# Second attention, second half of the tokens: the spare matmuls of batches 3 to 7 left out

## The chip, the cores and the metric

The kernel runs on all 8 cores of one Trainium2 chip. Each core computes one of the 8 sequences (256 tokens of 128 channels) on its own; no core waits for another. The time is that of the device in microseconds, from the start to the end of the slowest core. A core has TensorE (PE: matmuls, with weight loads that run beside them), VectorE (DVE), ScalarE (ACT), GpSimd (POOL) and DMA queues; each engine works through its own instructions in order and meets the others by semaphores.

## The reference, cut to what matters

Two layers, each an attention and a mixture of experts. The change lies in the attention of the second layer, 16 heads of 8 channels in 4 groups over 256 tokens:

```python
def _L1_attn_ref(X, W_q, W_k, W_v, W_o):
    Xr = rope(X)
    Q, K, V = ...                      # 16 query heads, 4 groups of keys and values, 8 channels
    scores = jnp.einsum('bghsd,bgtd->bghst', Q, K) / jnp.sqrt(jnp.float32(D_K))
    attn = jax.nn.softmax(scores + mask, axis=-1)
    out = jnp.einsum('bghst,bgtd->bghsd', attn, V)
    return out.reshape(b, s, D_MODEL) @ W_o.T
...
x = x + ga * _L1_attn_ref(h, ...)
h = _layernorm(x, axis=-1) * (1 + cb) + sb
x = x + gb * _L1_ffn_ref(h, ...)       # 4 layers of 4 experts, two of them weighted per token
```

## The kernel before

The 256 tokens of a core are two halves of 128 queries. Half 0 of the second attention sees 128 keys and half 1 sees 256. The scores of half 1 are made in 8 batches (`a1.NB[1]` is 8), each of two heads by 256 keys, which is one PSUM bank of 512 columns. A batch goes through five steps, here with the lines that the profile shows:

- scores, `pe_scores`, L1005: two matmuls over 24 rows (3 copies of 8 channels) and 256 columns on PE.
- mask and row minimum, `dve_mask`, L1019: two operations on DVE, which read PSUM and write `masked` (2 places).
- exponentials, `act_exps`, L1029: two operations on ACT, which write `probs` (4 places).
- turn, `pe_turn`, L1044: four transposes of 128x128 on PE; then `act_turned`, L1051, copies the bank to `turned` on ACT (for the last batch DVE does, L1058).
- product with the values, `pe_heads`, L1077: 8 matmuls of 32 columns by 128 for each key block, for two batches at a time, which the trace shows as 16.

Everything is ordered by hand. PE runs a loop over `n` from 0 to 10: step `n` issues the scores of batch `n + 1`, three spare matmuls, a piece of something else, the turn of batch `n - 2`, and at even `n` from 4 on the product of batches `n - 4` and `n - 3`. The piece of something else is, at `n` = 0, 1, 2, the end of half 0 (L1108, L1123, L1132), at `n` = 3 the transpose with which half 0 enters the second mixture of experts (`pe_enter`, L1225), and at `n` = 8 the turn of its normalised state (`e1.pe_turn`, L1262). At `n` = 9 the first matmuls of an expert follow (`e1.pe_up`, L1314), at `n` = 10 the last product. The other two engines follow orders of their own: ACT issues the exponentials of batch `n` and then the copy of batch `n - 2`; DVE issues the mask of batch `n`, and behind those of batches 3, 4, 6 and 7 steps of the norm of the entering half (L1150 to L1162, with a root and a product on POOL).

A spare matmul is a 128x128 float32 matmul of a tile of zeros with itself, into a bank that holds nothing. It waits for no semaphore and nobody waits for it:

```python
def keep_warm(pe, k, times, bank=None):
    for _ in range(times):
        pe.matmul((k.spare_ps if bank is None else bank)[:, 0:P], k.spare, k.spare, start=True, stop=True)
```

The trace shows each float32 matmul of 128 columns as two records, so three spare matmuls stand as "x6", and a transpose as one record. Waits that hold a step: `pe_scores` of batch n waits for the mask of batch n - 2; the mask of batch n for the exponentials of n - 2; `pe_turn` of n for the exponentials of n and the copy of n - 2; `pe_heads` for the copies of its two batches.

Of the kernel before, what the change touches and what calls it, by code (L numbers as in the profile page):

```python
# [133 lines left out]
# [5 lines that stand above are left out]
# [1319 lines left out]
def build(nc, k):  # L1458
# [20 lines left out]
    setup, a0, e0, a1, e1 = Setup(k), Attention0(k, norms), Experts0(k, norms), Attention1(k, norms), Experts1(k)  # L1479
# [399 lines left out]
    def _(pe):  # L1879
# [152 lines left out]
        for n in range(a1.NB[1] + 3):  # L2032
            if n + 1 < a1.NB[1]:
                a1.pe_scores(pe, 1, n + 1)
            if n < a1.NB[1]:
                keep_warm(pe, k, 3, b[0] if n else b[5])
            if n == 0:
                a1.pe_back(pe, 0, 0)
            if n == 1:
                a1.pe_turn_o(pe, 0)  # L2040
            if n == 2:
                a1.pe_out(pe, 0)
            if n == 3:
                e1.pe_enter(pe, a1, 0)
            if n == a1.NB[1]:
                e1.pe_turn(pe, 0)
            if 0 <= n - 2 < a1.NB[1]:
                a1.pe_turn(pe, 1, n - 2)
            if n == a1.NB[1] + 1:
                e1.pe_up(pe, 0)  # L2050
                pe.wait_ge(e1.x_kept, 1)
                a1.pe_back(pe, 1, 0)
                e1.pe_logits(pe, 0)
            if n >= 4 and n % 2 == 0:
                a1.pe_heads(pe, 1, n - 3)
# [133 lines left out]
```

How the kernel before makes its waits and increments, by code:

```python
def since(eng, sem, value):  # L94
    if value > 0:
        eng.wait_ge(sem, value)
# [69 lines left out]
    def dve_center(self, dve, at, src, dst):  # L166
        dve.wait_ge(self.sums, 3 * at + 1)
        dve.tensor_tensor(dst, src, self.bank(at)[:, 0:P], ALU.subtract).then_inc(self.steps, 1)
# [1 line left out]
    def dve_square(self, dve, at, dst):  # L170
        dve.wait_ge(self.steps, 5 * at + 1)
        dve.tensor_tensor(self.squares, dst, dst, ALU.mult).then_inc(self.steps, 1)
# [1 line left out]
    def pe_var(self, pe, at):  # L174
        pe.wait_ge(self.steps, 5 * at + 2)
        pe.matmul(self.bank(at)[:, P:P + 1], self.squares, self.k.mean_mat[:, 0:1], start=True, stop=True)\
          .then_inc(self.sums, 1)
# [1 line left out]
    def dve_eps(self, dve, at):  # L179
        dve.wait_ge(self.sums, 3 * at + 2)
        since(dve, self.rooted, at)
        dve.tensor_scalar(self.plus_eps, self.bank(at)[:, P:P + 1], EPS, None, ALU.add).then_inc(self.steps, 1)
# [1 line left out]
    def pool_root(self, pool, at):  # L184
        pool.wait_ge(self.steps, 5 * at + 3)
        pool.tensor_tensor(self.rstd, self.plus_eps, self.k.neg_half, ALU.pow).then_inc(self.rooted, 1)
# [1 line left out]
    def pe_wide(self, pe, at):  # L188
        pe.wait_ge(self.rooted, at + 1)
        widen(pe, self.k, self.bank(at)[:, 2 * P:3 * P], self.rstd).then_inc(self.sums, 1)
# [1 line left out]
    def dve_scale(self, dve, at, dst):  # L192
        dve.wait_ge(self.sums, 3 * at + 3)
        dve.tensor_tensor(dst, dst, self.bank(at)[:, 2 * P:3 * P], ALU.mult).then_inc(self.steps, 1)
# [188 lines left out]
    def act_distances(self, act):  # L383
        act.wait_ge(self.k.pool_set, 2)
        for n in range(2):
```

## Time and profile before

| | |
|---|---|
| time, median of 3 runs | 238.08 us (237.58 to 238.31) |
| the profiled execution | 240.51 us |
| span of its slowest core, core 4 | 238.7 us |
| spans of the other cores | 234.3 to 236.0 us |
| mean granted clock of the cores | 0.991 to 1.000 |
| busy on core 4 | PE 219.5 us (92%), DVE 158.0 (66%), ACT 110.6 (46%), POOL 67.1 (28%) |
| spare matmuls (L138) on core 4 | 96 records, 17.1 us busy, from 1.0 to 165.1 us |
| share of PE in the chain that ended last | 80%, of it L138 6% |

The span runs from the first to the last instruction of a core; 1.8 us of the profiled execution lie around it. The second attention's half 1 lies from about 150 to 170 us on core 4. The experts behind it (L1314 and L1340) take the rest. Lengths of matmuls overlap, since they are pipelined: what one costs is read from start to start.

### The profile page before, as it was taken

The page shows a single profiled execution, that of the slowest core. Times are in us where ns is not written, and L with a number is a line of the kernel's source. Part 1 is how long each engine was busy: PE and PEld are TensorE (multiplying, and loading weights), DVE is VectorE, ACT ScalarE, POOL GpSimd, SP SyncE. Part 2 cuts the span into 40 slices and gives each one's busy share as a digit, 9 for nine tenths or more (in the row PEclk, how much of TensorE's full clock was granted, in tenths as well). Part 3 has the DMA queues.
Part 4 walks back from the last instruction along what each step waited for, and adds up shares of the span by engine and source line. Part 5 has one row for each costly group of instructions (what it writes and reads, how often), then busy time and mean ns, then how long its engine had stood idle before and what let it go on. Part 6 is the DMA issues. An engine that isn't in the chain of part 4 may idle for free.

```text
span 238.7 us, 5289 instructions; the slowest of 8 cores (234.3 to 238.7 us)
## 1 busy us (share of the span) xinstructions
PE 219.5 (92%) x1887; PEld 192.2 (81%) x1887; DVE 158.0 (66%) x619; ACT 110.6 (46%) x289; POOL 67.1 (28%) x109
## 2 busy tenths in 40 slices
PE   8998988699898987899999989999969999999994
PEld 7987945464686666899999978888768999999994
DVE  2387576367846689647787754573657687777874
ACT  6522233248622492202125554576451566655662
POOL 4578333001520622203010000021314154523540
PEclk9999999999999999999999999999997999999999
DMA  6869999400600069996000013000000000000000
GB/s 178 181 155 203 203 310 340 149 0 4 246 0 1 3 217 296 318 321 258 0 4 0 3 33 143 4 1 0 3 0 0 3 1 3 1 3 1 3 11 11
DMA packets 8361, 21.56 MB, mean 90 GB/s; under 512 B 1712, under 2 KB 6064, under 8 KB 7696
## 3 DMA queue, kind: packets, MB, share of 16 engines
q1 hardware_dynamic: 7616, 20.31, 28.7%
q10 hardware_dynamic: 720, 0.92, 1.6%
q8 instruction: 15, 0.25, 0.4%
q14 instruction: 10, 0.08, 0.1%
HBM read 18.21 MB, written 0.13 MB: 77 GB/s over the span
## 4 chain that ended last, share of the span: by engine, by line
PE 80%; DVE 11%; ACT 3%; issue 3%; POOL 1%; DVEq 0%
PE bank L1314 12%; PE bank L1340 12%; PE bank L821 8%; PE bank L592 7%; PE bank L138 6%; PE bank L608 4%; PE bank L853 4%; PE bank L454 3%; PE bank L499 3%; PE bank L1077 3%; PE bank L1005 2%; PE bank L727 2%; PE bank L564 2%; PE bank L1044 2%; PE bank L741 2%
## 5 line engine op out<-in xcount | busy, mean ns | idle before, releaser
L1324 ACT ACTIVATE scores<-bank,pars 128x128 f32<-128x128 f32 x128 | 36.4, 370 | 27.5 <-PE bank L1314 27.5
L1340 PE MATMUL bank<-e_w,scores 128*128 128x128 f32 x256 | 34.4, 279 | 2.5 <-DVE scores L1368 2.2
L1314 PE MATMUL bank<-scores,e_w 128*128 128x128 f32 x256 | 35.3, 283 | 0.0
L1340 PEld LDWEIGHTS bank<-e_w,scores 128*128 128x128 f32 x256 | 31.5, 194 | 3.1 <-issue 2.6
L1314 PEld LDWEIGHTS bank<-scores,e_w 128*128 128x128 f32 x256 | 32.1, 197 | 0.2 <-issue 0.2
L821 PE MATMUL bank<-qk,e_w 128*128 128x128 f32 (+1 forms) x192 | 26.0, 278 | 0.0
L821 PEld LDWEIGHTS bank<-qk,e_w 128*128 128x128 f32 (+1 forms) x192 | 22.9, 182 | 0.7 <-issue 0.3
L592 PE MATMUL bank<-e_w,mlp_w 128*128 128x256 f32 (+4 forms) x88 | 20.7, 357 | 3.0 <-DVE e_w L579 1.6
L830 ACT ACTIVATE rope_parts<-bank 128x256 f32<-128x256 f32 (+1 forms) x24 | 9.1, 381 | 28.9 <-PE bank L821 24.1
L592 PEld LDWEIGHTS bank<-e_w,mlp_w 128*128 128x128 f32 x88 | 14.1, 189 | 8.1 <-ACT e_w L574 5.4
L574 ACT ACTIVATE e_w<-bank 64x256 f32<-64x256 f32 (+4 forms) x22 | 7.4, 338 | 28.2 <-PE bank L564 28.2
L138 PE MATMUL bank<-spare 128*128 128x128 f32 x96 | 17.1, 322 | 1.0 <-DVE spare L1656 1.0
L186 POOL TENSOR_TENSOR rstd<-var_plus_eps,neg_half 128x1 f32<-128x1 f32 x6 | 3.3, 551 | 47.8 <-DVE var_plus_eps L182 47.8
L1268 POOL TENSOR_SCALAR scores<-scores,pars 128x128 f32<-128x128 f32 x24 | 10.8, 456 | 21.0 <-DVE scores L1275 21.0
L138 PEld LDWEIGHTS bank<-spare 128*128 128x128 f32 x96 | 14.3, 223 | 2.5 <-DVE spare L1656 1.0
L662 POOL TENSOR_TENSOR logits_probs<-logits_probs,inv_row_sum 128x256 f32<-128x256 f32 (+5 forms) x8 | 7.9, 994 | 28.3 <-DVE inv_row_sum L669 28.3
L579 DVE COPY e_w<-bank 64x256 f32<-64x256 f32 (+4 forms) x22 | 8.3, 379 | 10.1 <-PE bank L564 9.7
L1368 DVE SCALAR_TENSOR_TENSOR scores<-bank,r_comb,scores 128x128 f32<-128x128 f32 x30 | 10.5, 349 | 6.3 <-PE bank L1340 5.9
L1029 ACT ACTIVATE logits_probs<-logits_probs 128x128 f32<-128x128 f32 (+1 forms) x32 | 12.3, 445 | 4.5 <-DVE logits_probs L1019 4.4
L600 ACT ACTIVATE hidden<-bank,cols 128x512 f32<-128x512 f32 (+4 forms) x22 | 13.1, 595 | 1.4 <-PE bank L592 1.4
L608 PE MATMUL bank<-hidden,mlp_w 128*64 128x256 f32 (+4 forms) x88 | 12.6, 366 | 0.8 <-ACT hidden L600 0.8
L838 DVE SCALAR_TENSOR_TENSOR rope_parts<-rope_parts,bank 128x256 f32<-128x256 f32 (+1 forms) x24 | 9.9, 414 | 4.9 <-ACT rope_parts L830 4.9
(183 smaller groups left out, 429.4 us busy)
## 6 DMA issues: line engine op xcount, KB each, us to landing
e_w<-in_e_w SPq DMA_DIRECT2D x4, 2048.0 KB, 19.7
e_w<-in_e_w SPq DMA_DIRECT2D x4, 960.0 KB, 11.7
e_w<-kerple_shifted SPq DMA_DIRECT2D x2, 1024.0 KB, 11.7
e_w<-in_w_qk SPq DMA_DIRECT2D x4, 256.0 KB, 6.0
e_w<-in_b_rows SPq DMA_DIRECT2D x1, 1024.0 KB, 5.0
a_w<-in_a_w SPq DMA_DIRECT2D x1, 849.0 KB, 6.5
e_w<-kerple_shifted SPq DMA_DIRECT2D x2, 256.0 KB, 3.8
w_v_o<-in_w_v SPq DMA_DIRECT2D x1, 512.0 KB, 14.8
```

The lines of the kernel that those rows point to most:

```text
L138: pe.matmul((k.spare_ps if bank is None else bank)[:, 0:P], k.spare, k.spare, start=True, stop=True)
L592: mm = pe.matmul(side_by_side(self.hid_ps[n % 2][:, a * w:a * w + w], STEPS[n]), weights, step_columns(values, STEPS[n]), start=True, stop ...
L600: act.activation(self.hid[:, n % 2, 0:2 * w], self.hid_ps[n % 2][:, 0:2 * w], ACT.Gelu, bias=self.cols[:, 3:4])\
L608: mm = pe.matmul(self.step_ps(n)[64 * half:64 * half + 64, 0:w], self.w2, self.hid[:, n % 2, half * w:half * w + w], start=False, stop=Tru ...
L821: mm = pe.matmul(self.up_place(h, u)[:, j, a, :], self.w[:, e, c0:c0 + n], self.xe[:, e, :], start=True, stop=True)
L838: dve.scalar_tensor_tensor(self.linear[0:n, at % 2], self.tanh[0:n, at % 2], 1.0, a[:, :, 0, :], ALU.add, ALU.mult)\
L1029: op = act.activation(self.probs[:, at % self.SLOTS, cols], self.masked[:, at % self.MASKED, cols], ACT.Exp, scale=-1.0, bias=self.low[:, ...
L1268: return eng.tensor_scalar(self.xe[:, g % self.XS, :], src, self.par(l, e), self.par(l, E1 + e), ALU.mult, ALU.add)
L1314: mm = pe.matmul(self.h_ps[g % self.UPS][:, P * fc:P * fc + P], self.w[:, i // HALVES, e, P * fc:P * fc + P], self.xe[:, g % self.XS, :], ...
L1324: op = act.activation(self.hid[:, g % self.HS, fc, :], self.h_ps[g % self.UPS][:, P * fc:P * fc + P], ACT.Gelu, bias=self.par(i // HALVES, ...
L1340: mm = pe.matmul(self.y_ps[g % 2][:, 0:P], self.hid[:, g % self.HS, fc, :], self.w[:, i // HALVES, e, F1 + P * fc:F1 + P * fc + P], start= ...
L1368: dve.scalar_tensor_tensor(dst, y, comb, self.acc, ALU.mult, ALU.add).then_inc(self.tw_done, 1)
```

## The change

The spare matmuls of the loop are issued at `n` = 0, 1 and 2 alone. Those of `n` = 3 to 7 go: 5 times 3 matmuls. Nothing is added, and no wait changes.

```diff
         for n in range(a1.NB[1] + 3):
             if n + 1 < a1.NB[1]:
                 a1.pe_scores(pe, 1, n + 1)
-            if n < a1.NB[1]:
+            if n < 3:
                 keep_warm(pe, k, 3, b[0] if n else b[5])
```

The first place is PE's order at `n` = 3 and 4, from the scores of batch 4. Before:

```order
L1005 MATMUL bank<-a_k,a_q 128x256 x2
L138 MATMUL bank<-spare 128x128 x3
L1225 MATMUL bank<-cols,x 128x128
L1044 MATMUL bank<-cols,logits_probs 128x128 x4
L1005 MATMUL bank<-a_k,a_q 128x256 x2
L138 MATMUL bank<-spare 128x128 x3
L1044 MATMUL bank<-cols,logits_probs 128x128 x4
L1077 MATMUL bank<-qk,logits_probs 32x128 x8
```

The same place in the changed kernel:

```order
L1005 MATMUL bank<-a_k,a_q 128x256 x2
L1225 MATMUL bank<-cols,x 128x128
L1044 MATMUL bank<-cols,logits_probs 128x128 x4
L1005 MATMUL bank<-a_k,a_q 128x256 x2
L1044 MATMUL bank<-cols,logits_probs 128x128 x4
L1077 MATMUL bank<-qk,logits_probs 32x128 x8
```

The turns, the entering transpose and the product keep their order and close up. The second place is PE's order at `n` = 6 to 8, from the turn of batch 4. Before:

```order
L1044 MATMUL bank<-cols,logits_probs 128x128 x4
L1077 MATMUL bank<-qk,logits_probs 32x128 x8
L138 MATMUL bank<-spare 128x128 x3
L1044 MATMUL bank<-cols,logits_probs 128x128 x4
L1262 MATMUL bank<-cols,scores 128x128
L1044 MATMUL bank<-cols,logits_probs 128x128 x4
L1077 MATMUL bank<-qk,logits_probs 32x128 x8
```

In the changed kernel:

```order
L1044 MATMUL bank<-cols,logits_probs 128x128 x4
L1077 MATMUL bank<-qk,logits_probs 32x128 x8
L1044 MATMUL bank<-cols,logits_probs 128x128 x4
L1262 MATMUL bank<-cols,scores 128x128
L1044 MATMUL bank<-cols,logits_probs 128x128 x4
L1077 MATMUL bank<-qk,logits_probs 32x128 x8
```

The turn of batch 5 follows the product of batches 2 and 3 at once. The orders of DVE, ACT, POOL and the DMA queues are the same in both kernels.

## Rows read from the trace of the kernel before

**Rows 1.** All cores: span of each, and its mean granted TensorE clock
```profile
core 2: 235.3 us, clock 0.991
...
core 4: 238.7 us, clock 0.992
core 5: 235.6 us, clock 1.000
```

**Rows 2.** Chain that ended last, core 4, 155 to 167 us: start, us, what
```profile
by line: PE bank L138 36.0%; PE bank L1044 22.0%; PE bank L1077 20.9%; PE bank L1005 14.3%; ACT qk L1051 5.1%; PE bank L1132 0.9%; PE bank L1225 0.9%; issue 0.6%
...
155.52 0.43 PE bank L1005 x2
155.95 0.86 PE bank L138 x6
...
164.54 0.86 PE bank L138 x6
...
165.88 0.61 ACT qk L1051
...
166.53 0.52 PE bank L1077 x5
```

**Rows 3.** TensorE in order of time, core 4: start, length, line, tiles, count
```profile
155.45 0.50 PE L1005 MATMUL bank<-a_k,a_q 24*128 24x256 f32 x2
155.88 0.94 PE L138 MATMUL bank<-spare 128*128 128x128 f32 x6
156.65 0.27 PE L1225 MATMUL bank<-cols,x 128*128 128x128 f32 x1
...
158.49 0.60 PE L1044 MATMUL bank<-cols,logits_probs 128*128 128x128 f32 x4
159.02 1.07 PE L1077 MATMUL bank<-qk,logits_probs 128*32 128x128 f32 x16
160.02 0.50 PE L1005 MATMUL bank<-a_k,a_q 24*128 24x256 f32 x2
...
165.25 0.60 PE L1044 MATMUL bank<-cols,logits_probs 128*128 128x128 f32 x4
```

**Rows 4.** ScalarE in order of time, core 4
```profile
158.48 0.91 ACT L1029 ACTIVATE logits_probs<-logits_probs 128x256 f32<-128x256 f32 x2 [0.48 <-DVE logits_probs L1019]
159.29 0.57 ACT L1051 ACTIVATE qk<-bank 128x512 f32<-128x512 f32 x1
159.77 0.90 ACT L1029 ACTIVATE logits_probs<-logits_probs 128x256 f32<-128x256 f32 x2
...
165.88 0.60 ACT L1051 ACTIVATE qk<-bank 128x512 f32<-128x512 f32 x1 [0.91 <-PE bank L1044]
```

**Rows 5.** VectorE in order of time, core 4
```profile
157.66 0.42 DVE L1019 CUSTOM_DVE_ANT_0 logits_probs<-bank,a_w 128x256 f32<-128x256 f32 x1
158.01 0.08 DVE L1019 DVE_READ_ACCUMULATOR2_ANT logits_probs<- 128x1 f32 x1
...
160.56 0.42 DVE L1019 CUSTOM_DVE_ANT_0 logits_probs<-bank,a_w 128x256 f32<-128x256 f32 x1 [0.90 <-issue]
...
165.99 0.41 DVE L1268 TENSOR_SCALAR scores<-bank,pars 128x128 f32<-128x128 f32 x1 [2.67 <-PE bank L1262]
```

**Rows 6.** Busy time by stretch: first line core 4, second core 2
```profile
165.25:168.00 2.75, 2.61 (x31) 2.17 (x30) 0.96 (x3) 2.09 (x4) 1.29 (x3) 1.00 0.00 0
...
176.50:179.90 3.40, 3.30 (x15) 3.33 (x16) 2.17 (x12) 0.00 (x0) 0.86 (x3) 0.50 0.00 0
```

**Rows 7.** TensorE in order of time, core 2, behind the attention
```profile
174.96 1.13 PE L1340 MATMUL bank<-e_w,scores 128*128 128x128 f32 x8 [1.82 <-DVE scores L1368]
...
181.64 1.16 PE L1340 MATMUL bank<-e_w,scores 128*128 128x128 f32 x8 [0.34 <-ACT scores L1324]
```

**Rows 8.** TensorE in order of time, core 5, behind the attention
```profile
176.86 1.13 PE L1340 MATMUL bank<-e_w,scores 128*128 128x128 f32 x8 [1.83 <-DVE scores L1368]
...
181.98 1.16 PE L1340 MATMUL bank<-e_w,scores 128*128 128x128 f32 x8 [0.34 <-ACT scores L1324]
```

## The prediction, made before the changed kernel was run

> **What bounds the kernel now.** First the spans of the cores. Core 4 ends last, at 238.7 us; core 5 shows 235.6 and core 2 235.3 [rows 1]. Core 4 is an outlier of this one execution, which took 240.51 us, 2.43 above the median of 238.08. So I work out a difference from the trace and take it off the median; taken off the profiled execution it gives the matching figure.
>
> Then the chain that ended last, through the second attention's half 1 on core 4, 155 to 167 us. The reader is to see in its summary line that it is nearly all PE, and that 36.0% of this piece is L138, the spare matmuls [rows 2]. PE goes from the scores of a batch (0.43) into three spare matmuls (0.86) and on, five times from 155.95 to 164.54, and only at 165.88 does the chain touch another engine, ACT's copy of batch 5, for which the product at 166.53 waits [rows 2]. So here the filling is on the path: a matmul nobody waits for still holds up what is queued behind it, and PE has no idle time in which it could hide.
>
> Last, the order of time on PE, ACT and DVE, for what each step costs when nothing is in its way, and so for what is late next once the filling is gone.
>
> **What is removed.** From the first spare matmul (155.88) to what follows it (156.65) are 0.77 us; the chain's 0.86 counts ends of pipelined matmuls and is a little too much [rows 2, 3]. Five times 0.77 is **3.85 us**, the most that the edit itself can take from PE's queue. Nothing is added; no DMA, wait or queue is moved.
>
> **What is late next.** I follow the first steps. At `n` = 3 the entering transpose stands behind the spare matmuls and would start 0.77 earlier. DVE's statistics wait for it, and the mask of batch 4 stands behind them, at 157.66 [rows 3, 5]; so that mask, and the exponentials of batch 4 that it releases 0.82 later (158.48) [rows 4, 5], also start 0.77 earlier, at 157.71.
>
> From there three engines race to the product at 166.53.
>
> - ACT. The exponentials of a batch occupy it 0.81 (158.48 to 159.29), a copy 0.48 (159.29 to 159.77) [rows 4]. From the start of exponentials 4 to that of copy 5 it has 4 exponentials and 3 copies: 4 x 0.81 + 3 x 0.48 = 4.68. Before, this stretch takes 165.88 - 158.48 = 7.40 [rows 4], because the copies wait for turns that stand behind filling on PE. So ACT alone gives back 7.40 - 4.68 = 2.72.
> - PE. Its own work from the scores of batch 4 (155.45) to that product is, by starts: scores 0.43, a turn in front of another kind of matmul 0.53 (158.49 to 159.02), a product 1.00 (159.02 to 160.02) [rows 3]; for a single transpose I take 0.11, an estimate from a turn's four records. Four scores (batches 4 to 7), turns 1, 2, 3, 4 and 6 at 0.53, turn 5, which a transpose follows, at 0.43, two products and the two single transposes: 1.72 + 2.65 + 0.43 + 2.00 + 0.22 = 7.02. PE gets to the product at 162.47, or about 162.65 with a short wait for the copy of batch 1 in front of the first product (that copy depends on ACT's exponentials of batch 3, which don't move).
> - ACT's copy 5 starts at 157.71 + 4.68 = 162.39, and the product can start 0.65 later (165.88 to 166.53 in the chain [rows 2]), at **163.04**.
> - DVE. A mask is two operations 0.35 apart [rows 5], so 0.70, under ACT's 1.29 for a batch. The loop from a score (160.02) over its mask (160.56) [rows 3, 5] and 0.82 to the exponentials takes 1.36 for two batches in flight. Not a bound.
>
> So ACT takes over, with PE some 0.4 us ahead of it: the product starts at 163.04 instead of 166.53, **3.49 us** earlier, of the 3.85 removed. PE is the nearest rival for the bound. A turn right behind scores is a pair that the trace does not show there; if each such place costs 0.1 more, as a turn in front of another kind costs 0.1 more than in front of a transpose, PE is 0.4 to 0.5 later, equal to ACT, the entering transpose is 0.1 later too, and 3.3 us remain. If copies and exponentials were released still earlier, 3.85 is the end. I take 3.45.
>
> **Behind it.** All that follows on PE is queued behind this product: the turn of batch 7, the experts, the last product, half 0's and half 1's entry. These hang on one another by latencies (a turn takes 0.63 from its start at 165.25 to ACT's copy at 165.88 [rows 3, 4]) and move together; the weights that they need are issued and landed before the attention. I cost that at nothing given back. The nearest cover is that of the entering norm, whose last step feeds the transpose at L1262. Before, DVE waited 2.67 us for that transpose with nothing else to do [rows 5], so its input was ready some 2.4 early. In the changed kernel PE gets there 3.4 to 3.7 earlier, and the input only about 1.7: the mask of batch 6 moves from 160.56 to 159.2 with its scores (160.02 - 1.35, behind one filling removed at `n` = 3, one at `n` = 4, less the short wait), and the statistics, mask 7 and the last step queue behind it. Some 0.4 us of cover are left. If it fails, PE waits there, up to the 0.4 that it would wait for ACT anyway, and beyond that one for one.
>
> **The clock.** The filling may have been what kept TensorE at its full clock. The clock does fall once in this trace, behind the attention: on core 2 to 0.50 in 176.5 to 179.9, that is 1.2 of 2.4 GHz, after PE had idled 1.82 for DVE [rows 6, 7]. The granted clock stands third from the end of such a row. The price is read off by comparing core 2 with core 5, whose clock is 1.000: from one L1340 to a later one 181.64 - 174.96 = 6.68 against 181.98 - 176.86 = 5.12, so **1.56 us** for one fall [rows 7, 8]. Against a fall inside the attention: in 165.25 to 168.00 on core 4, behind the last spare matmul, PE ran nothing but transposes and products of 32 columns, with a short wait, and was granted 1.00 [rows 6]. But that stretch is 2.75 us, and the changed kernel makes it about 9 us.
>
> The Trainium skill, in "TensorE: Matmul & The Clock Gate", section "Part 4: PE-mode transpose", says that transposes do not count as PE being busy in the way that gives the full clock. By that rule the changed stretch, with a third of PE's time in transposes, would be at risk; the stretch of 2.75 us speaks against it, though weakly.
>
> **The rivals.**
>
> 1. As forecast: 3.3 to 3.85 us gained, 234.2 to 234.8. Chance 0.60.
> 2. One fall of the clock more, in the thinned stretch or on a core that ends late and had none before: 238.08 - 3.45 + 1.56 = 236.2. For it: core 2 and core 4 fell once (0.991, 0.992) and core 5 did not (1.000) [rows 1], in the same program, so it hangs on little. Against: PE stays occupied about nine tenths of the stretch. Chance 0.18.
> 3. ACT does not hold its pace back to back, or a release between engines is longer than where queues had slack: half of the gain, 236.3. Every place of this is shown once in the rows, so 0.08.
> 4. Nothing gained, 238.1: the filling was in front of a wait that ends when it ends. Against it speaks that PE shows no wait from 155.5 to 165.9 [rows 2]. Chance 0.06.
> 5. Slower: the clock falls at the last spare matmul and stays low until an expert's matmuls raise it. PE's 7.0 us up to the product, and the product and turn behind it (1.5), would take twice as long: + 8.5, less the 0.4 that PE waits anyway, less 3.45, which gives 242.7. It decides, slower against faster, once PE spends more than 3.45 + 0.4 = about 3.9 us of this work at half the clock. Chance 0.08.
>
> The rule of the Trainium skill named above, in "TensorE: Matmul & The Clock Gate", would bring case 5 about.
>
> **How the numbers follow.** The likeliest is the first, 238.08 - 3.45 = **234.6 us** (237.1 for an execution like the profiled one, core 4's span 235.2). Its own range is 234.2 to 234.8, and with the scatter of the runs (237.58 to 238.31) 233.9 to 235.0. Case 2 and 3 pull the upper end to 236.7; what lies outside is cases 4 and 5, 0.14, and a little. Range 233.8 to 236.8. A difference under 0.3% (0.7 us) can't be told from none in this kernel. Faster by more than that: cases 1 to 3, 0.86. Within it: 0.06. Slower: 0.08.
>
> **What would show it.** L138 with 66 records instead of 96. On core 4 or its like, from exponentials 4 to copy 5 some 4.7 us, ACT without a wait for PE in between, and PE waiting about 0.4 for ACT ahead of the product of batches 4 and 5. From that product to the end the same length as before. The granted clock 1.00 up to the idle time behind the attention. The prediction is wrong if the clock shows half speed in the stretch, if ACT has gaps there while PE is busy, or if the gain at the product is lost again before the end.

## The result, and the profile after

The changed kernel takes **235.19 us** (median of 6 runs, 234.21 to 235.23), against 238.32 for the kernel before on the same chip (6 runs): a ratio of 0.9867, with a 95% interval of 0.9846 to 0.9888, so 3.2 us less (2.7 to 3.7). One of the six runs of the kernel before took 271.05 us, in a slower state in which some cores show a lower clock; the ratios here and below leave such runs out, the medians do not. The profiled execution took 234.21 us, its slowest core 232.3.

The page of the profiled execution, with the row of the granted clock, and then its group of the spare matmuls, now 66 records (behind the count: busy us, mean ns of one, idle before them):

```profile
span 232.3 us, 5229 instructions; the slowest of 8 cores (230.9 to 232.3 us)
...
PE 214.4 (92%) x1857; PEld 186.9 (80%) x1857; DVE 157.7 (68%) x619; ACT 110.0 (47%) x289; POOL 66.9 (29%) x109
...
PEclk9999999999999999999999999999999999999999
```

```profile
L138 PE MATMUL bank<-spare 128*128 128x128 f32 x66 | 12.4, 336 | 1.0 <-DVE spare L1656 1.0
```

All cores, span and mean granted clock, which answer to [rows 1]:

```profile
core 0: 231.9 us, clock 0.991
core 1: 230.9 us, clock 0.993
...
core 4: 232.3 us, clock 0.985
...
core 6: 232.3 us, clock 0.998
```

Where the time went is best seen with fixed marks in the program, because the cores reach the second attention up to some us apart. I take, on each core, the start of half 0's last product (147.24 on core 6 after), of the exponentials of batches 0, 3 and 4 of half 1, of ACT's copy 5, and of the first matmul of L1314 (163.18). Differences between starts, in us, equal to within 0.02 on all cores as long as the clock stays up (the last three rows give ranges over the cores):

```
                        before   after
half 0's product -> exps 0   2.99    2.99
exps 0 -> exps 3          4.55    4.55
exps 3 -> exps 4          2.26    1.54   (-0.72)
exps 4 -> copy 5          7.41    4.71   (-2.70)
copy 5 -> first L1314     2.14    2.15
half 0's product -> first L1314   19.35   15.93   (-3.42)
first L1314 -> end, clock up      69.14 to 69.18   69.16 to 69.19
first L1314 -> end, one fall      70.7 to 70.8   70.7 to 70.8   (cores 2, 3, 4 before; 0, 3, 5, 7 after)
first L1314 -> end, a fall twice as long    -    71.59   (core 4)
```

So 3.42 us are gone from the attention on every core, and the rest has the same length where the clock does the same. TensorE in order of time, core 6 after, which answers to [rows 3]:

```profile
154.01 0.50 PE L1005 MATMUL bank<-a_k,a_q 24*128 24x256 f32 x2
154.44 0.33 PE L1225 MATMUL bank<-cols,x 128*128 128x128 f32 x1
154.61 0.60 PE L1044 MATMUL bank<-cols,logits_probs 128*128 128x128 f32 x4
155.14 0.50 PE L1005 MATMUL bank<-a_k,a_q 24*128 24x256 f32 x2
155.57 0.66 PE L1044 MATMUL bank<-cols,logits_probs 128*128 128x128 f32 x4
156.31 1.07 PE L1077 MATMUL bank<-qk,logits_probs 128*32 128x128 f32 x16
157.31 0.50 PE L1005 MATMUL bank<-a_k,a_q 24*128 24x256 f32 x2
157.74 0.66 PE L1044 MATMUL bank<-cols,logits_probs 128*128 128x128 f32 x4
158.32 0.50 PE L1005 MATMUL bank<-a_k,a_q 24*128 24x256 f32 x2
158.75 0.66 PE L1044 MATMUL bank<-cols,logits_probs 128*128 128x128 f32 x4
159.34 1.07 PE L1077 MATMUL bank<-qk,logits_probs 128*32 128x128 f32 x16
160.34 0.66 PE L1044 MATMUL bank<-cols,logits_probs 128*128 128x128 f32 x4
160.83 0.27 PE L1262 MATMUL bank<-cols,scores 128*128 128x128 f32 x1
160.94 0.60 PE L1044 MATMUL bank<-cols,logits_probs 128*128 128x128 f32 x4
161.68 1.07 PE L1077 MATMUL bank<-qk,logits_probs 128*32 128x128 f32 x16
```

The reader is to see that from 156.31 to 160.94 each group starts before the one ahead of it has ended (156.31 + 1.07 = 157.38, and the next starts at 157.31): PE has no gap. And ACT, same core, which answers to [rows 4], in brackets what it waited for:

```profile
156.32 0.91 ACT L1029 ACTIVATE logits_probs<-logits_probs 128x256 f32<-128x256 f32 x2 [0.16 <-DVE logits_probs L1019]
157.14 0.57 ACT L1051 ACTIVATE qk<-bank 128x512 f32<-128x512 f32 x1
...
160.20 0.90 ACT L1029 ACTIVATE logits_probs<-logits_probs 128x256 f32<-128x256 f32 x2
161.03 0.60 ACT L1051 ACTIVATE qk<-bank 128x512 f32<-128x512 f32 x1
```

ACT waits once, 0.16, ahead of exponentials 4, and for nothing that its rows show up to copy 5. So both engines are full here. DVE's wait for the transpose at L1262, which answers to [rows 5]:

```profile
161.14 0.41 DVE L1268 TENSOR_SCALAR scores<-bank,pars 128x128 f32<-128x128 f32 x1 [0.87 <-PE bank L1262]
```

The summary of the chain over 150 to 165 us, core 6, goes the same way: L138, at 13.8%, is down to the three groups of `n` = 0 to 2, and ACT's exponentials have come in.

```profile
by line: ACT logits_probs L1029 18.7%; PE bank L138 13.8%; PE bank L1077 10.1%; issue 9.8%; PE bank L1005 8.9%; ACT qk L1051 8.1%; PE bank L1044 6.9%; PE bank L1314 6.0%; DVE logits_probs L1019 5.1%; PE bank L1108 4.4%; DVE token_stats L115
```

The clock by stretch: core 6 from 155 to 165, then core 4 behind the attention (PE, PEld, DVE, ACT, POOL busy, and behind them the granted clock):

```profile
155.00:165.00 10.00, 9.77 (x103) 7.84 (x103) 6.99 (x37) 9.17 (x21) 3.31 (x7) 1.00 0.00 0
```

```profile
168.90:172.30 3.40, 1.57 (x13) 1.27 (x12) 2.70 (x10) 0.75 (x3) 0.55 (x2) 1.00 0.00 0
172.30:175.70 3.40, 3.00 (x14) 2.93 (x14) 2.20 (x10) 0.00 (x0) 0.53 (x2) 0.50 0.00 0
175.70:179.10 3.40, 3.40 (x18) 3.40 (x17) 2.93 (x14) 1.51 (x6) 2.77 (x5) 0.50 0.00 0
```

From the turn at 153.48 to the first L1314 at 163.18 core 6 runs nothing but scores, transposes and products of 32 columns, at 1.00, and no core's clock falls there. Behind the attention PE waits for DVE, and there core 4 runs at 1.2 of 2.4 GHz for 6.8 us.

### The profile page after: what moved, and what is told of

It is laid out like the page before. It is cut to its first block, busy times and chain, and to the rows that moved or that the text cites. A ratio compares the mean times of both kernels' runs of the same rounds, so it can differ in the third digit from the quotient of the medians.

```text
span 232.3 us, 5229 instructions; the slowest of 8 cores (230.9 to 232.3 us)
## 1 busy us (share of the span) xinstructions
PE 214.4 (92%) x1857; PEld 186.9 (80%) x1857; DVE 157.7 (68%) x619; ACT 110.0 (47%) x289; POOL 66.9 (29%) x109
## 4 chain that ended last, share of the span: by engine, by line
PE 77%; DVE 12%; ACT 5%; issue 3%; POOL 2%; DVEq 0%; ACTq 0%
PE bank L1314 12%; PE bank L1340 12%; PE bank L821 8%; PE bank L592 7%; PE bank L138 4%; PE bank L608 4%; PE bank L853 4%; PE bank L454 3%; PE bank L499 3%; PE bank L727 2%; PE bank L564 2%; PE bank L1005 2%; PE bank L1077 2%; PE bank L741 2%; PE bank L131 1%
## 5 line engine op out<-in xcount | busy, mean ns | idle before, releaser
L1340 PE MATMUL bank<-e_w,scores 128*128 128x128 f32 x256 | 33.9, 276 | 2.6 <-DVE scores L1368 2.2
L1314 PE MATMUL bank<-scores,e_w 128*128 128x128 f32 x256 | 34.3, 278 | 0.0
L1314 PEld LDWEIGHTS bank<-scores,e_w 128*128 128x128 f32 x256 | 31.1, 192 | 0.2 <-issue 0.2
L138 PE MATMUL bank<-spare 128*128 128x128 f32 x66 | 12.4, 336 | 1.0 <-DVE spare L1656 1.0
L467 DVE TENSOR_TENSOR e_w<-bank,rope 128x1024 f32<-128x1024 f32 x8 | 9.8, 1223 | 4.9 <-PE bank L454 4.7
```

The lines of the kernel that those rows point to most:

```text
L1314: mm = pe.matmul(self.h_ps[g % self.UPS][:, P * fc:P * fc + P], self.w[:, i // HALVES, e, P * fc:P * fc + P], self.xe[:, g % self.XS, :], ...
L1340: mm = pe.matmul(self.y_ps[g % 2][:, 0:P], self.hid[:, g % self.HS, fc, :], self.w[:, i // HALVES, e, F1 + P * fc:F1 + P * fc + P], start= ...
```

## The experiments

Three questions: are the two parts worth what the forecast gave them and do they add up; which engine holds what is left; and what do the spare matmuls do for the clock, inside the attention and behind it. Where a time of the attention is given, it is the stretch from half 0's last product to the first L1314 (19.35 before, 15.93 after). Each ratio is to the kernel before on the same chip.

**One part alone: only the group of `n` = 3 removed.**

```diff
-            if n < 3:
+            if n < a1.NB[1] and n != 3:
```

> The spare matmuls of step n = 3 alone are left out, those of 4 to 7 stay. Theory (the gain has two parts, one through the entering transpose and the mask behind it, one through ScalarE's pace): from the exponentials of batch 3 to those of batch 4 takes 0.72 us less than before (2.26 before, 1.54), and from there to the copy of batch 5 stays at 7.4; the kernel gains 0.7 us. Rival (the filling of n = 3 is covered, the whole gain comes from n = 4 to 7): no time from this one, 238.3.

Measured: exps 3 to exps 4 took 1.53 instead of 2.26, exps 4 to copy 5 7.41 as before, the attention 18.63: 0.72 less on each core. The kernel's time did not show it: 238.84 against 237.76 us, 1.0017 (0.9989 to 1.0045). The profile says why: its late cores were those whose clock fell behind the attention, core 6 once (70.80 from the first L1314 to the end), cores 4 and 5 for twice the length (71.63 and 71.69). These cores had also reached the attention 1.1 to 1.6 us after cores 0 to 3; but so had core 7, which had no fall and ended at 234.9.

```profile
core 0: 233.7 us, clock 0.991
...
core 4: 237.3 us, clock 0.986
core 5: 237.4 us, clock 0.986
```

```profile
177.50:184.00 6.50, 6.22 (x29) 6.25 (x30) 4.91 (x23) 1.44 (x6) 3.30 (x6) 0.50 0.00 0
```

The second fence is core 5, with the granted clock at 0.50 through 6.5 us. So the local term held, and in this execution the falls behind the attention hid it; the pair with that taken away stands below.

**The other part alone: the groups of `n` = 4 to 7 removed.**

```diff
-            if n < 3:
+            if n < 4:
```

> The spare matmuls of n = 4 to 7 are left out, those of n = 3 stay. Theory: the exponentials of batch 4 start as before, and from them to the copy of batch 5 ScalarE runs without a gap in 4.7 us instead of 7.4: 2.7 us gained, which with the 0.7 of n = 3 alone makes the 3.4 of the whole change. Rival (TensorE stays the bound): 4 x 0.77 = 3.1 us gained.

Measured: exps 3 to exps 4 2.26 as before, exps 4 to copy 5 4.64, the attention 16.57: 2.78 less. The time was 235.16 us, 0.988 (0.9855 to 0.9905). 0.72 + 2.78 = 3.50, and the change, with both, takes 3.42: the parts add up to within 0.08. Nearly all of the 0.08 is that ACT takes 4.64 for its seven steps here and 4.71 in the changed kernel. Here the turn of batch 5 starts 0.79 ahead of copy 5 (159.35 to 160.14 on core 6), there 0.69, so there PE holds ACT up a little.

**One spare matmul each in place of three at `n` = 3 to 7.**

```diff
-            if n < 3:
-                keep_warm(pe, k, 3, b[0] if n else b[5])
+            if n < a1.NB[1]:
+                keep_warm(pe, k, 3 if n < 3 else 1, b[0] if n else b[5])
```

> One spare matmul instead of three at n = 3 to 7. Theory: TensorE is only 0.2 us ahead of ScalarE without any, and five spare matmuls of 0.26 us are 1.3, so TensorE is the bound again by about 1.1: up to the product of batches 4 and 5 about 2.3 us are gained over before, and 1.1 lost against the changed kernel. Rival (the engines have room for a little filling, since ScalarE sets the pace): the changed kernel's 3.4 us gained, nothing lost.

Measured: exps 3 to 4 1.81, exps 4 to copy 5 5.62, the attention 17.12, so 1.19 more than in the changed kernel; 236.72 us, 0.9947 (0.9925 to 0.9969). PE, then ACT, core 6:

```profile
158.08 0.49 PE L138 MATMUL bank<-spare 128*128 128x128 f32 x2
158.40 0.60 PE L1044 MATMUL bank<-cols,logits_probs 128*128 128x128 f32 x4
158.93 0.49 PE L1005 MATMUL bank<-a_k,a_q 24*128 24x256 f32 x2
```

```profile
159.04 0.60 ACT L1051 ACTIVATE qk<-bank 128x512 f32<-128x512 f32 x1 [0.30 <-PE bank L1044]
...
162.18 0.60 ACT L1051 ACTIVATE qk<-bank 128x512 f32<-128x512 f32 x1 [0.46 <-PE bank L1044]
```

A spare matmul behind scores takes 0.32 of PE's queue (158.08 to 158.40), and the turn behind it 0.53 instead of 0.58 in the changed kernel. Five are at most 1.60, less 0.27, since three turns behind scores, the turn of batch 5 and the entering transpose each take 0.05 or 0.06 less behind a spare matmul: 1.33, of which 1.19 came through, and ACT waits for PE again. So PE had 0.2 of room at most.

**No spare matmuls in the loop at all.**

```diff
-            if n < 3:
-                keep_warm(pe, k, 3, b[0] if n else b[5])
```

> No spare matmuls in the loop at all: those of n = 0 to 2 (9, 2.3 us of TensorE) go too. Theory (what follows them waits for VectorE's masks and ScalarE's exponentials, one after another): the exponentials of batch 3 start 0.6 to 0.7 us earlier than in the changed kernel, behind them nothing changes, so 0.6 us faster than it. First rival (they are covered wholly): no difference to the changed kernel. Second rival (these are what keeps the clock up): the granted clock falls inside the attention, 1.6 us or more lost.

Measured: 241.0 us, 1.013 (1.0096 to 1.0163), slower than before. From exps 0 to exps 3 the gain was there while the clock was up (3.93 instead of 4.55), but the clock fell inside the attention on all eight cores, between 150.7 and 154.0, and stayed low 3.4 us on one core, 6.8 on three, 10.2 on one and 13.7 on three. The attention took 16.68 to 21.16, and on two cores (2 and 4) the clock fell once more behind it. Core 2, by stretch, and then PE ahead of the fall and in it:

```profile
149.90:153.30 3.40, 2.15 (x12) 1.41 (x11) 2.39 (x15) 2.75 (x7) 0.00 (x0) 1.00 0.00 0
153.30:158.00 4.70, 4.70 (x23) 3.29 (x23) 3.49 (x21) 3.65 (x9) 1.47 (x3) 0.50 0.01 2
158.00:163.00 5.00, 5.00 (x28) 3.39 (x26) 2.35 (x14) 2.39 (x6) 0.55 (x1) 0.50 0.01 3
```

```profile
152.58 0.49 PE L1132 MATMUL bank<-logits_probs,a_w 128*128 128x128 f32 x2 [0.60 <-ACT logits_probs L1128]
...
157.26 1.92 PE L1077 MATMUL bank<-qk,logits_probs 128*32 128x128 f32 x16
...
167.75 0.66 PE L1044 MATMUL bank<-cols,logits_probs 128*128 128x128 f32 x4
```

Ahead of the fall PE had waits (three on this core, the last of 0.60). Behind it PE is busy the whole time and is still granted 0.50; a product takes 1.92 instead of 1.07. This is the mechanism of the prediction's rival 5, with its place further ahead. Its second half, that the clock stays low until an expert's matmuls raise it, did not come: on all eight cores the clock was back at 1.00 between 1.3 and 5.9 us ahead of the first L1314, and PE had then run nothing but scores, transposes and products of 32 columns for at least 5.2 us. On core 2 the turn at 167.75 has its full pace again (0.66 long, where the one at 164.50 took 1.12), with the first L1314 at 168.24. Core 1, whose clock rose at 158.2, ahead of the rise and then behind it, with the first L1314 at 164.17:

```profile
152.00:158.00 6.00, 6.00 (x33) 4.32 (x31) 3.65 (x21) 4.29 (x9) 1.46 (x3) 0.50 0.00 1
158.40:164.00 5.60, 5.46 (x56) 4.22 (x57) 3.16 (x17) 4.54 (x9) 1.69 (x4) 1.00 0.00 0
```

**More work on ACT, in the kernel before and in the changed one.** Four exponentials of 128x256 more, ahead of those of batches 4 to 7, into a place nobody reads then.

```diff
+        if h == 1 and 4 <= n < 8:
+            act.activation(self.k.parts_place[:, L * (n - 4):L * (n - 3)],
+                self.masked[:, at % self.MASKED, 0:L], ACT.Exp, scale=-1.0)
```

> The kernel before, with one more exponential of 128x256 on ScalarE ahead of those of batches 4 to 7; its output is not used. Such an operation occupies ScalarE 0.4 us, four are 1.6. Theory (before, TensorE sets the pace and ScalarE has gaps): no or almost no time, from the exponentials of batch 4 to the copy of batch 5 still 7.4 us. Rival (ScalarE is already close to a bound before): up to 1.6 us more.

> The changed kernel with the same four operations on ScalarE. Theory (ScalarE sets the pace now): all 1.6 us come through, 4.7 becomes 6.3 from the exponentials of batch 4 to the copy of batch 5. Rival (TensorE or a latency still sets the pace): less than half of it.

Measured, in the kernel before: the attention 19.34 to 19.36, as before; 238.63 us, 1.0003 (0.9969 to 1.0037). In the changed kernel: the attention 17.08, 1.15 more; 237.24 us, 0.9941 (0.9916 to 0.9967). ACT there, core 6:

```profile
156.56 0.41 ACT L1028 ACTIVATE rope_parts<-logits_probs 128x256 f32<-128x256 f32 x1
156.87 0.90 ACT L1031 ACTIVATE logits_probs<-logits_probs 128x256 f32<-128x256 f32 x2
157.67 0.58 ACT L1053 ACTIVATE qk<-bank 128x512 f32<-128x512 f32 x1
```

An operation takes 0.31 of ACT's time (156.56 to 156.87), less than the 0.40 that I expected (it has no bias, as the kernel's own exponentials do), and the first of the four 0.33, so four are 1.26, and 91% of it comes through. ACT was free before and is full after; its room is some 0.1.

**Filling behind the attention.** The changed kernel, with six spare matmuls where PE then waits 1.82 for DVE:

```diff
         e1.pe_down(pe, 1)
+        keep_warm(pe, k, 6, b[0][:, 2 * P:])
         e1.pe_down(pe, 2)
```

> The changed kernel with six spare matmuls in front of the expert's second product behind the attention, where TensorE waits 1.82 us for VectorE; they take about 1.4 us of that. Theory (that idle time is what lets the clock fall on six of the eight cores, late ones among them, for 1.6 to 2.4 us): no core falls there, from the expert's first matmul to the end 69.2 us on every core, and the kernel gains 0.3 to 1 us over the changed one, since the slowest core sets the time. Rival (the fall comes from something else, or the filling holds up the product behind it): falls stay, or every core is longer than 69.2.

Measured: from the first L1314 to the end 69.15 to 69.20 on all eight cores, so no core's clock falls there any more (5 of 8 in the profile after, not the 6 that I had counted). PE, core 6: the filling takes PE's idle time, and 0.48 of the wait are left.

```profile
173.06 1.50 PE L138 MATMUL bank<-spare 128*128 128x128 f32 x12
175.05 1.13 PE L1340 MATMUL bank<-e_w,scores 128*128 128x128 f32 x8 [0.48 <-DVE scores L1368]
```

The time was 234.97 us, 0.9844 (0.9816 to 0.9872). That is against the kernel before on one chip (238.7). The changed kernel was run again on another, together with the last three experiments:

> The changed kernel once more, on the same chip as the three before, to have them beside each other: 3.2 us faster than before, as measured, half a microsecond slower than with the filling behind the attention.

Measured: 234.58 us, 0.9853 (0.9817 to 0.9889), the attention 15.93, and again falls on three cores behind it (one of twice the length, 71.70). So the filling does what it is for on each core, and its gain in the kernel's time, 0.0009 between two ratios of different chips, is not told from nothing.

**The same filling, and two spare matmuls each at `n` = 0 to 2 in place of three.**

```diff
-                keep_warm(pe, k, 3, b[0] if n else b[5])
+                keep_warm(pe, k, 2, b[0] if n else b[5])
```

> The same with two spare matmuls instead of three at n = 0 to 2. Theory: most of the 0.62 us that leaving all nine out gave from the exponentials of batch 0 to those of batch 3 are gained, and the clock stays up in the attention, so this beats the run before it by 0.5 us. Rival: with a third less filling the clock falls inside the attention on some cores as it did with none, and the time is 3 us or more longer.

Measured: 234.41 us, 0.983 (0.9799 to 0.9861), the lowest of all; exps 0 to exps 3 4.32 instead of 4.55, the attention 15.71, no fall in it or behind it. Against the three each, 0.22 less in the attention; in the kernel's time 0.3 by the ratios (0.6 by the medians), within the interval.

**One each at `n` = 0 to 2, and the filling.**

```diff
-                keep_warm(pe, k, 3, b[0] if n else b[5])
+                keep_warm(pe, k, 1, b[0] if n else b[5])
```

> The changed kernel with the filling behind the attention and one spare matmul instead of three at n = 0 to 2. Theory (the last filling before a stretch thin in matmuls is what carries the clock over it): with one each TensorE idles again between the steps of n = 0 to 2 and the clock falls inside the attention on at least some cores; slower than with two each. Rival (a little is enough): 0.2 to 0.4 us faster than with two each, no fall.

Measured: on cores 0, 1, 5 and 6 the attention takes 15.50. On cores 2, 3, 4 and 7 the clock falls in it and stays low for 13.7, 13.7, 6.8 and 10.2 us (the attention 21.18, 21.33, 18.40 and 19.86). Here too the clock was back at 1.00 ahead of the first L1314, by 1.2 to 6.0 us. The longest falls cost 5.7 and 5.8 us of the attention. The time is that of these cores: 239.25 us, 1.0031 (0.9998 to 1.0064).

```profile
core 1: 229.9 us, clock 1.000
core 2: 237.4 us, clock 0.971
core 3: 236.9 us, clock 0.964
```

**The filling in the kernel before, and with the part of `n` = 3 alone.** This pair takes the falls behind the attention out of the comparison that failed above.

```diff
+        keep_warm(pe, k, 6, b[0][:, 2 * P:])
```

> The kernel before with the six spare matmuls in TensorE's idle time behind the attention. Theory (the clock's fall there is the same cost in every kernel of this family and no part of the change): no core falls behind the attention, 0.3 to 0.8 us faster than before. Rival (only the changed kernel suffers from it): no difference to before.

```diff
+            if n < a1.NB[1] and n != 3:
...
+        keep_warm(pe, k, 6, b[0][:, 2 * P:])
```

> The spare matmuls of n = 3 alone left out, as in the first experiment, and the idle time behind the attention filled. There the 0.73 us won in the attention did not show in the kernel's time, and late cores had a low clock for twice as long behind the attention. Theory (that fall ate the gain): with the fall gone this is 0.7 us faster than the kernel before with the same filling, and 1 us or more faster than before. Rival (something else ate it): no faster than the kernel before with the filling.

Measured: 237.68 us, 0.998 (0.996 to 1.0), and 237.03 us, 0.9943 (0.992 to 0.9965). From the first L1314 to the end both have 69.15 to 69.24 on every core. The difference of the two ratios is 0.0037, or 0.9 us (0.65 by the medians; the two intervals just touch), for 0.72 in the attention. And from the filled kernel before to the filled changed one, each against the kernel before on its own chip, it is 0.998 - 0.9844 = 0.0136, or 3.2 us, for the 3.42 of the attention.

## Why the prediction was right, and where it was not

- **The filling stood on the path, 3.85 at most.** Right. 3.42 of it came off the attention on each core; the term at `n` = 3, forecast at 0.77, measured 0.72.
- **The product starts 3.49 earlier; I took 3.45.** Measured 3.42: 0.72 of the 0.77 up to exponentials 4, and 2.70 of the 2.72 behind them. Exps 4 to copy 5, forecast at 4.68, took 4.71.
- **ACT takes over, with PE some 0.4 ahead of it.** This step missed: PE was not 0.4 ahead but level. From the scores of batch 4 to the end of the turn ahead of the product PE takes 161.47 - 154.01 = 7.46 (160.94 + 0.53), not the 7.02 + 0.18 = 7.20 of my sum. A turn right behind scores takes 0.58 and 0.59 until the next group (157.74 to 158.32, and 158.75 to 159.34), which no row of before showed; I had taken 0.53 for both. A third, ahead of the first product, takes 0.74 with its wait (155.57 to 156.31), not 0.71; the turn of batch 5 takes 0.49 (160.34 to 160.83), not 0.43, and the entering transpose 0.17 (154.44 to 154.61), not 0.11: 0.05 + 0.06 + 0.03 + 0.06 + 0.06 = 0.26. The 0.21 that PE then waits for the product (161.47 to 161.68) is the way from the turn of batch 5 over copy 5, 0.69 to the copy and 0.65 on, which PE can't shorten by being early. The two tests of room say the same: 0.1 on ACT, 0.2 at most on PE. The forecast had this as a possibility ("PE is 0.4 to 0.5 later, equal to ACT", 3.3 left); the cost, 0.03, is small because the two bounds lie so close. That is in part luck: the sum for PE was 0.26 short, and had it been short by 0.2 more, PE would have set the time and the gain would have been smaller by about that. The 4.64 of ACT where PE is further ahead (the groups of `n` = 4 to 7 alone removed) bears out that the two are level with both parts gone.
- **Nothing given back behind it.** Right: 69.14 to 69.19 on cores that did not fall, before and after. DVE waited 0.87 for the transpose at L1262 (2.67 in [rows 5], which the forecast read as an input ready 2.4 early), so by the same reading 0.6 of that cover is left, not 0.4.
- **The clock inside the attention.** It stayed at 1.00 on all cores, as forecast. By the Trainium skill ("TensorE: Matmul & The Clock Gate", section "Part 4: PE-mode transpose") transposes do not count as PE being busy as matmuls do. By that rule the changed stretch was at risk. (The forecast put a third of PE's time there in transposes; by its own sum it is 3.30 of 7.02, nearly half.) In the changed kernel it did not come to that, by the row at 1.00. Where the clock had fallen ahead of the stretch, 5 us of PE without a gap, of transposes, scores and narrow products, were granted 0.50 (the row of 158 to 163 above), which is as the rule would have it; but the clock also came back to 1.00 within such work, on each of the 12 cores where it had fallen (8 with no spare matmuls in the loop, 4 with one each). So this mix, nearly half of it transposes, both kept and regained the full clock, and which of its parts does so no run here tells apart. The weight I gave rival 5 rested on the thinned stretch; in kernels without filling from `n` = 3 on, what stands ahead of it decides: with three or two spare matmuls at each of `n` = 0 to 2 the clock held, with one it fell on 4 cores, with none on 8. Whether filling from `n` = 3 on would have held it with less ahead was not run. Rival 5 took a low clock through the whole stretch at 8.5 us; the longest measured with one each, 13.7 us, cost 5.7 and 5.8, and ended ahead of the experts.
- **The clock behind the attention.** Rival 2, one fall more on the core that counts, did not come in the profiled execution: core 6, which ended last, had none. It was close, since core 4, with a fall of twice the length, ended at the same 232.3. There were 5 falls after and 3 before, but 3 again when the changed kernel was run once more, so that the change brings more of them is not shown. The price of one fall, 1.56 in the forecast, measured 1.5 to 1.7 (70.70 to 70.83 less 69.16); one of twice the length, which the forecast did not have, costs 2.43 (71.59 - 69.16). Between 3.42 in the attention and 3.2 in the kernel's time lie 0.2 us, less than the interval.
- **The total.** 234.6 forecast, 235.19 measured; of the 0.6, 0.24 is that the kernel before had a median of 238.32 here and not the 238.08 that I subtracted from, and 0.03 is the attention. The rest, 0.3, is put down to how late cores and falls happened to meet and to the scatter of the medians (the same kernel gave 234.58 in another set of runs); that is not shown.

Open is what decides on which cores the clock falls behind the attention: the changed kernel, with waits of 1.82 and 0.40, has it on 5 and on 3 cores in two executions, and the two kernels with one part alone on 3 and on 1. Why some cores reach the attention later, core 6 with the filling 1.4 us after core 6 in the profile after, was not tried either; this and the falls set which core ends last.

## What to carry to other kernels

Work that nobody waits for costs its full length in the queue of the engine that bounds the stretch, up to where the next engine takes over, and that point can be worked out from the rows of before; price each pair of neighbours on its own (a turn between scores took 0.58, not 0.53), since the margin between two bounds is smaller than these differences. Spare matmuls that keep the clock up are worth their place ahead of waits, not in work that is dense already: here two each at `n` = 0 to 2 held it and none were needed from `n` = 3 on, while one or none at `n` = 0 to 2 lost it for up to 13.7 us. When a local gain does not show in the time of eight cores, cut the span at marks in the program on each core before calling it lost.

## What was not expected of the hardware

- TensorE went through 9.7 us of scores, transposes and products of 32 columns at a granted clock of 1.00 when it entered at 1.00 (all 8 cores), and stayed at 0.50 for 3.4 to 13.7 us in and around the same instructions when the clock had fallen ahead of them, though busy (5.00 of 5.00 us in the row of 158 to 163). On all 12 cores where that happened it came back to 1.00 within these instructions, 1.2 to 6.0 us ahead of the first expert matmul.
- A wait of 1.82 us and one of 0.40 behind it brought the clock down on 3 to 5 of 8 cores in the profiles of before and after; with six spare matmuls in the first, which leave 0.48, and the 0.40, on none of 8, in all five kernels that had them. A fall costs 1.5 to 1.7 us there, one of twice the length 2.4 to 2.5.
- An exponential of 128x256 without a bias, between other ACT work, took 0.31 us of it, where the kernel's own two, with a bias, take 0.81 in a row.
